# Butterfly matmuls with two PSUM banks a side, preparatory work moved into the setup, and the fill of seven sweeps dealt out anew

## The chip, the cores and the metric

The kernel runs on all 8 cores of one Trainium2 chip, one batch element on each, as the same program with no exchange between cores. The metric is the device time of the slowest core in microseconds (us).

## The reference

A stack of four layers with 512 tokens and 128 features for each batch element. Only layer 0 is touched by the change:

```
x  = L0_attn_u
xn = layernorm(x)
s  = mixer(xn)                # Mamba-like scan whose normed output y feeds back into its own inputs
g  = silu(experts(xn))        # 8 experts 128 -> 512 -> 128, each token goes to one of them
x  = x + s * g
# mixer, one step
xBC = silu(xBC_t + y_prev @ W_rxbc.T);  dt = softplus(silu(dt_t + y_prev @ W_rdt.T) + dt_bias)
state = state * exp(dt*A) + dt * x * B;  y = (state * C).sum(-1) + D * x
y = rmsnorm(y * silu(z)) * norm_w
```

Layer 3 has a feed-forward network whose weights are products of "butterfly" stages (`butterfly(h, up_weights, 512)`, and the same with `down_weights`). These products depend on weights alone and are formed in layer 0's setup.

## The kernel before

Features lie on the 128 partitions and tokens in the free dimension. Each engine has its own hand-written instruction order; semaphores connect them. TensorE shows as PE, VectorE as DVE, ScalarE as ACT, GpSimd as POOL, SyncE's DMA queue as SP.

**Setup** (`setup_stage`). It norms the input, projects it to six blocks (`project`, moved by ScalarE's `projected`), runs the convolution taps (VectorE), finds the expert of each token (affinities `aff_mm`, key transposes `pick_mm`, `pickT`, and a broadcast through DRAM into `xe`), computes coefficients (`ct_mm`, `coefT`), and two `bias_row` matmuls for layer 3. Between these steps stand 14 groups of butterfly blocks: 7 inner steps k of two sides, UP and DOWN, and 4 blocks b in each; group g is k = g // 2, side = g % 2. For each block, an engine makes a scaled swap matrix (`make_mats`: ScalarE for UP, GpSimd for DOWN, in `mats`, shown as l_GM in the trace), TensorE multiplies the state with it into PSUM (`mix`, L247), and VectorE adds the scaled old state (`move`, L255). `mats` has two buffers a side, so a group's matrices wait for the mixes of step k - 2. The PSUM banks of the mixes are 5, 6 and 7 in turn, and block n waits for the move of block n - 3.

**Sweeps** (`recurrence`). The feedback is solved by seven sweeps over all tokens: two in bf16 (k = 0, 1; the first has no feedback) and five in fp32 (k = 2 to 6). The feedback weight matrix `w_r` has three bf16 parts; part 1 and 2 are what the former ones leave over. Sweeps 0 and 1 use one part, sweeps 2 and 3 three, sweeps 4 to 6 two. A sweep on TensorE is: `feed_back(0)`, dt matmul (L699), `feed_back(1)`, small matmuls on lda (L707, L708), decay matmuls (`log_decays`, L716, four), bT (L680 or L679 x3), G (L729), xT (L680 x8), chunk states (L745), own_chunks and past_chunks (L769, L778), and for each half a mean square (L785). VectorE's part of the chunk is: dt chain up to lda (L979), four additions (L983), the small copy (L991), Gm, dtxe and dtx, states and GM (L1011 to L1023), and for each half skip, past part and gating (L1044), then the feedback (L1053, L1055, L1059). ScalarE squares (L914) and does Ln and Exp (L917, L919) of each half.

**Fill.** The experts are 68 units of matmuls (L653, L655, L661): 4 blocks of 9 up units (8 experts and a bias), then 32 down units. `FILL` says how many stand at each place of a sweep on TensorE: head (behind feed_back(1)), cross (behind the last decay matmul), own (between the halves), tail (behind past_chunks(1)), after (between the mean squares). `filled` has ScalarE apply Relu (L862) when a block of up units is complete. The expert inputs `xe[e]` are the broadcast choice times the scaled norm (`hidden_input` on ScalarE, `picked_input` L815 on GpSimd).

In setup, SyncE loads all weights in the order of the program; the last two (`w1`, `w2`, 2 MB each) stand ahead of the wait for `pickT`. The later layers' loads follow the first sweep's wait for `rest`.

## Time and profile before

| what | us |
|---|---|
| median of three runs (512.69, 514.39, 542.93) | 514.39 |
| the profiled execution | 513.35 |
| its span on the slowest core (core 4) | 511.4 |
| spans of the eight cores | 505.2 to 511.4 |
| core 4: setup's last instruction ends | 62.52 |
| core 4: seven sweeps | 63.74 to 261.73 |
| core 4: TensorE, VectorE, ScalarE, GpSimd busy | 427.9, 345.2, 295.1, 188.7 |

Times within the span are read from the start of the first instruction on core 4. The profiled execution's own time is 1.95 us more than its span.

### The profile page before, as it was taken

To read this page: it belongs to the slowest core of one execution; us is meant where nothing else is said; L and a number is where in the kernel's file an instruction comes from. 1 tells how busy PE (TensorE), PEld (TensorE's weight loads), DVE (VectorE), ACT (ScalarE), POOL (GpSimd) and SP (SyncE) were. 2 spreads that over 40 slices of the span, in tenths; PEclk is the share of its full clock that TensorE was granted. 3 is DMA by queue.
4 is the path that set the end of the run, shared out by engine and by line. 5 is a ranking of instruction groups with operands and counts; after the bars stand their busy time and mean duration, and the time that the engine had idled before them with its cause. 6 is when DMAs were issued, how large, how long until landed. Compare 5 with 4: busy or idle time off the path is not lost. (4 is left out here: it accounts for less than half of the span.)

```text
span 511.4 us, 8611 instructions; the slowest of 8 cores (505.2 to 511.4 us)
## 1 busy us (share of the span) xinstructions
PE 427.9 (84%) x2874; PEld 266.6 (52%) x2874; DVE 345.2 (68%) x920; ACT 295.1 (58%) x681; POOL 188.7 (37%) x211
## 2 busy tenths in 40 slices
PE   3768757879999898998965687799999968899994
PEld 2545633436666566665732345444666343577772
DVE  3594659585656778696965645467888144999994
ACT  4251873545526262626344255648999265899993
POOL 3213188212106061423306600170850013899950
PEclk9586857999999999999966879898999988999997
DMA  7942000830000000000003673166310003600000
GB/s 196 269 154 106 5 1 1 275 110 0 1 1 0 3 0 1 0 2 1 1 0 67 223 196 139 38 156 136 66 24 2 1 10 97 140 1 4 1 3 21
DMA packets 15025, 31.39 MB, mean 61 GB/s; under 512 B 4884, under 2 KB 9316, under 8 KB 14180
## 3 DMA queue, kind: packets, MB, share of 16 engines
q1 hardware_dynamic: 14980, 30.82, 21.8%
q8 instruction: 25, 0.41, 0.4%
q14 instruction: 20, 0.16, 0.1%
HBM read 28.84 MB, written 1.97 MB: 60 GB/s over the span
## 5 line engine op out<-in xcount | busy, mean ns | idle before, releaser
L1655 ACT ACTIVATE l_sc<-l_sc,l_nmax 128x512 f32<-128x512 f32 (+3 forms) x128 | 81.0, 636 | 6.2 <-DVE l_nmax L1720 5.9
L1720 DVE CUSTOM_DVE_ANT_0 l_sc<-bank,l_gb 128x512 f32<-128x512 f32 (+3 forms) x128 | 71.8, 585 | 7.4 <-PE bank L1597 6.7
L1604 PE MATMUL bank<-ident,l_sc 128*128 128x128 f32 x416 | 69.9, 282 | 5.1 <-ACT l_sc L1655 3.9
L1604 PEld LDWEIGHTS bank<-ident,l_sc 128*128 128x128 f32 x416 | 48.6, 142 | 25.9 <-ACT l_sc L1655 22.0
L1688 POOL TENSOR_TENSOR l_gb<-l_position_bias,l_gate 128x512 f32<-128x512 f32 x56 | 58.0, 1061 | 7.9 <-DVE l_nmax L1720 7.8
L834 POOL TENSOR_TENSOR l_lda_upto<-l_upto,l_lda 128x512 f32<-128x512 f32 x20 | 20.2, 1040 | 102.5 <-DVE l_lda L979 102.5
L1597 PE MATMUL bank<-k_stack,q_stack 96*128 96x512 bf16 (+3 forms) x128 | 43.2, 348 | 0.3 <-DMA k_stack<-l_parts_dram_k 0.3
L1584 DVE COPY l_PT<-bank 128x512 f32<-128x512 f32 (+3 forms) x64 | 37.7, 588 | 3.5 <-PE bank L1604 3.0
L653 PE MATMUL bank<-l_xe,l_position_bias 128*128 128x512 f32 x64 | 33.4, 655 | 0.0
L1582 ACT ACTIVATE l_PT<-bank 128x512 f32<-128x512 f32 (+3 forms) x64 | 32.0, 500 | 0.0
L1614 PE MATMUL bank<-l_PT,l_vm 128*32 128x128 f32 x832 | 29.6, 278 | 1.8 <-DVE l_PT L1584 1.8
L1498 POOL MEMSET l_vm<- 128x2048 f32 x2 | 3.6, 1809 | 71.8 <-POOLq L43 71.8
L661 PE MATMUL bank<-l_position_bias 128*128 128x512 f32 x64 | 30.1, 593 | 0.0
L236 POOL TENSOR_TENSOR l_GM<-l_act,l_coef 128x128 f32<-128x128 f32 x28 | 12.0, 449 | 38.3 <-PE bank L247 30.3
L914 ACT ACTIVATE l_t<-l_g 128x512 f32<-128x512 f32 (+1 forms) x14 | 8.7, 622 | 29.3 <-DVE l_g L1044 29.3
L688 PE MATMUL bank<-l_Yb,l_w_r 128*128 128x256 bf16 x208 | 24.7, 273 | 0.0
L1655 ACT ACTIVATION_READ_ACCUMULATOR l_sc<-l_sc,l_nmax 128x1 f32 x128 | 24.7, 193 | 0.0
L1614 PEld LDWEIGHTS bank<-l_PT,l_vm 128*32 128x32 f32 x832 | 20.9, 110 | 7.2 <-ACT l_PT L1582 4.0
L1023 DVE TENSOR_TENSOR l_GM<-l_decay,l_Gm 128x512 f32<-128x512 f32 (+1 forms) x28 | 23.5, 838 | 0.0
L1677 POOL TENSOR_TENSOR l_gb<-w_rel,w_slope 128x512 f32<-128x512 f32 x16 | 16.2, 1040 | 15.4 <-DVE l_nmax L1720 15.3
L688 PEld LDWEIGHTS bank<-l_Yb,l_w_r 128*128 128x128 bf16 x208 | 19.6, 98 | 3.1 <-DVE l_Yb L1059 0.8
L247 PE MATMUL bank<-l_g,l_GM 128*128 128x129 f32 x56 | 11.7, 354 | 9.3 <-ACT l_GM L234 3.8
(389 smaller groups left out, 959.3 us busy)
## 6 DMA issues: line engine op xcount, KB each, us to landing
l_position_bias<-l_bias_rows_dram SPq DMA_DIRECT2D x16, 448.0 KB, 6.6
l_position_bias<-in_w SPq DMA_DIRECT2D x2, 2048.0 KB
l_xe<-moe_pick SPq DMA_DIRECT2D x1, 2048.0 KB, 8.9
l_position_bias<-moe_coef SPq DMA_DIRECT2D x1, 2048.0 KB, 9.7
l_share<-l_share_dram SPq DMA_DIRECT2D x4, 512.0 KB, 6.2
q_stack<-l_parts_dram_q SPq DMA_DIRECT2D x2, 864.0 KB
k_stack<-l_parts_dram_k SPq DMA_DIRECT2D x6, 288.0 KB
l_parts_dram_q<-l_parts SPq DMA_DIRECT2D x6, 128.0 KB, 1.7
```

The source lines that it names most:

```text
L653: pe.matmul(bank[:, :], w["w1"][:, e, f * P:(f + 1) * P], w["xe"][:, e, :], start=(e == 0), stop=False)
L661: last = pe.matmul(ps[UP_BANKS[e % 2]][:, :], w["w2"][:, e, f, :], w["h"][:, f, :], start=(f == 0), stop=(f == FT - 1))
L688: last = pe.matmul(ps[n][:, HALVES[q]], w_r[:, part, h, p * P:(p + 1) * P], Yb[:, h, HALVES[q]], start=(h == 0 and part == 0), stop=(h == ...
L1023: dve.tensor_tensor(GM[:, c, :, :], decay[:, c, :, :], Gm[:, c, :][:, None, :].to_broadcast([P, NHM, P]), ALU.mult).then_inc(s["GM_done"], 1)
L1582: engine.activation(dst, src, ACT.Copy).then_inc(s["act_copied"], 1)
L1584: engine.tensor_copy(dst, src).then_inc(s[copier(n) + "_copied"], 1)
L1597: pe.matmul(ps[SCORE_BANKS[n % NBUF]][:, 0:k], stacks[0][:, g, c, i * P:(i + 1) * P], stacks[1][:, g, c, 0:k], start=True, stop=True).then ...
L1604: last = pe.transpose(ps[TURN_BANKS[n % NTURN]][:, j * P:(j + 1) * P], sc[:, n % RING_TILES, j * P:(j + 1) * P], mem["ident"][:, :])
L1614: last = pe.matmul(ps[OUT_BANK][cols, i * P:(i + 1) * P], vm[:, g, j, cols], PT[:, m % 2, c, j, :], start=False, stop=(g == GROUPS - 1 and ...
L1655: act.activation(sc[:, n % RING_TILES, 0:k], sc[:, n % RING_TILES, 0:k], ACT.Exp, scale=-1.0, bias=nmax[:, n:n + 1], accum_out=rsum[:, i, ...
L1688: pool.tensor_tensor(t["gb"][:, n % n_gate, :], bias(h, i), gate[:, i, h:h + 1].to_broadcast([P, NT]), ALU.mult).then_inc(s["pool_gated"], 1)
L1720: dve.tensor_tensor_reduce(sc[:, n % RING_TILES, 0:k], mem["ps"][SCORE_BANKS[n % NBUF]][:, 0:k], b, 1.0, 3e38, ALU.add, ALU.min, nmax[:, n ...
```

## The change

It gives each side of the butterfly two banks (UP 6 and 7, DOWN 4 and 5) with two blocks side by side in each. A mix then waits for the move of the pair in the step before, and a move for the mix of its pair. The mean and the coefficient transposes go from bank 4 to bank 3, where the affinities, key transposes and dt matmuls are; waits are added for that, and mix(1) and the third projection go ahead of steps they stood behind. ScalarE makes the DOWN matrices from step 3 on. The parts of `w_r` and the first four experts' inputs are made in the setup instead of sweep 0; the last 2 MB load is issued behind the broadcast of the choice. In the sweeps, bT, G and xT stand ahead of the decay matmuls or between them, mean_square(0) goes ahead of the fill, a place "fed" comes in behind feed_back(0), "after" goes, and `FILL` has new numbers: 15, 14, 12, 8, 7, 6 and 6 units instead of 12, 14, 11, 8, 8, 8 and 7.

```diff
-BUTTERFLY_BANKS = (5, 6, 7)
...
+BUTTERFLY_BANKS = ((6, 7), (4, 5))
...
-    MEAN_BANK, SMALL_BANK, ROW_BANK = 4, 3, 0
+    MEAN_BANK, SMALL_BANK, ROW_BANK = 3, 3, 0
...
+        ON_GPSIMD = 3
+
+        def mixed_at(side, b):
+            return ps[BUTTERFLY_BANKS[side][b // 2]][:, (b % 2) * (P + 1):(b % 2) * (P + 1) + width(side)]
+
+        def make_mats(engine, g, by_act):
             for n, k, side, b, st in butterfly_blocks(g):
...
-                if side == UP:
-                    engine.activation(dst, swap[:, st, :], ACT.Copy, scale=scale).then_inc(s["crossed_up"], 1)
+                if by_act:
+                    engine.activation(dst, swap[:, st, :], ACT.Copy, scale=scale).then_inc(s["crossed_up" if side == UP else "crossed_late"], 1)
                 else:
                     engine.tensor_tensor(dst, swap[:, st, :], scale.to_broadcast([P, P]), ALU.mult).then_inc(s["crossed_down"], 1)
...
-                pe.wait_ge(s[crossed[side]], FT3 * k + b + 1)
-                if n >= len(BUTTERFLY_BANKS):
-                    pe.wait_ge(s["moved"], n - len(BUTTERFLY_BANKS) + 1)
+                if side == DOWN and k >= ON_GPSIMD:
+                    pe.wait_ge(s["crossed_late"], FT3 * (k - ON_GPSIMD) + b + 1)
+                else:
+                    pe.wait_ge(s["crossed_up" if side == UP else "crossed_down"], FT3 * k + b + 1)
                 if k:
-                    pe.wait_ge(s["moved"], block_of(k - 1, side, b) + 1)
+                    pe.wait_ge(s["moved"], block_of(k - 1, side, b | 1) + 1)
                 elif side == DOWN:
                     pe.wait_ge(s["across"], 2 * FT3)
-                pe.matmul(ps[BUTTERFLY_BANKS[n % 3]][:, 0:width(side)], mats[:, 2 * (k % 2) + side, b, :], (up if side == UP else down)[:, b, 0:width(side)],
+                pe.matmul(mixed_at(side, b), mats[:, 2 * (k % 2) + side, b, :], (up if side == UP else down)[:, b, 0:width(side)],
                           start=True, stop=True).then_inc(s["mixed"], 1)
...
-                dve.wait_ge(s["mixed"], n + 1)
+                dve.wait_ge(s["mixed"], block_of(k, side, b | 1) + 1)
                 dve.scalar_tensor_tensor(new[:, b, 0:width(side)], state[:, b, 0:width(side)], coef[:, side, OWN, st, b:b + 1],
-                                         ps[BUTTERFLY_BANKS[n % 3]][:, 0:width(side)], ALU.mult, ALU.add).then_inc(s["moved"], 1)
+                                         mixed_at(side, b), ALU.mult, ALU.add).then_inc(s["moved"], 1)
...
-            for dst, src in w["loads"][MIX_FIRST:]:
+            for dst, src in w["loads"][MIX_FIRST:-1]:
                 sp.dma_start(dst, src).then_inc(signal["experts_loaded"], 16)
             pick_dram = nc.dram_tensor("moe_pick", (NE, TOK), F32, kind="Internal").ap()
             sp.wait_ge(signal["pick_done"], 1)
             sp.dma_start(pick_dram, w["pickT"][:, :]).then_inc(signal["pick_stored"], 16)
             sp.wait_ge(signal["pick_stored"], 16)
             sp.dma_start(w["xe"][:, :, :], pick_dram.partition_broadcast(P)).then_inc(signal["pick_spread"], 16)
+            for dst, src in w["loads"][-1:]:
+                sp.dma_start(dst, src).then_inc(signal["experts_loaded"], 16)
             sp.wait_ge(signal["ct_done"], 1)
             sp.dma_start(w["coef_dram"], w["coefT"][:, :]).then_inc(signal["stored"], 16)
...
-            make_mats(pool, 5)
-            for g in range(7, GROUPS_OF_BLOCKS, 2):
-                make_mats(pool, g)
+            make_mats(pool, 5, False)
+            pool.wait_ge(s["r_parts"], 1)
+            pool.tensor_tensor(w_raw, w_raw, m["w_r"][:, 0, :, :], ALU.subtract).then_inc(s["r_parts"], 1)
             pool.wait_ge(s["ident_loaded"], 16)
             pool.wait_ge(s["set"], 3)
             starting_weights(pool, m, start)
+            pool.wait_ge(s["r_parts"], 3)
+            pool.tensor_tensor(m["w_r"][:, 2, :, :], w_raw, m["w_r"][:, 1, :, :], ALU.subtract).then_inc(signal["rest"], 1)
+            pool.wait_ge(signal["pick_spread"], 16)
+            for e in range(FT):
+                pool.wait_ge(signal["t_ready"], e + 1)
+                pool.tensor_tensor(w["xe"][:, e, :], w["xe"][:, e, :], w["h"][:, e, :], ALU.mult).then_inc(signal["xe_done"], 1)
...
             mix(pe, 0)
             pe.wait_ge(s["n_out"], 2)
             pe.matmul(ps[MEAN_BANK][:, :], mem["ones_mean"][:, :], xn[:, :], start=True, stop=True).then_inc(s["ln_mm"], 1)
+            mix(pe, 1)
             pe.wait_ge(signal["moe_loaded"], 16 * MIX_FIRST)
+            pe.wait_ge(s["ln_c"], 1)
             for t in range(CK):
                 last = pe.matmul(ps[SMALL_BANK][:, t * NE:(t + 1) * NE], xn[:, t * P:(t + 1) * P], w["cent"][:, :], start=True, stop=True)
             last.then_inc(s["aff_mm"], 1)
-            mix(pe, 1)
             pe.wait_ge(s["in_loaded"], 48)
             project(0)
             project(1)
             mix(pe, 2)
             pe.wait_ge(s["ln_sq"], 1)
+            pe.wait_ge(s["a1"], 1)
             pe.matmul(ps[MEAN_BANK][:, :], mem["ones_mean"][:, :], w["sq"], start=True, stop=True).then_inc(s["ln_mm"], 1)
+            project(2)
+            mix(pe, 3)
             pe.wait_ge(s["oh"], 1)
+            pe.wait_ge(s["ln_ln"], 1)
             pe.wait_ge(s["ident_loaded"], 16)
             for t in range(CK):
                 last = pe.transpose(ps[SMALL_BANK][0:NE, t * P:(t + 1) * P], key[:, t, :], mem["ident"][:, :])
             last.then_inc(s["pick_mm"], 1)
-            project(2)
-            mix(pe, 3)
             project(3)
             mix(pe, 4)
             project(4)
             mix(pe, 5)
             project(5)
             pe.wait_ge(s["coef_done"], 1)
-            pe.wait_ge(s["ln_ln"], 1)
+            pe.wait_ge(signal["pick_done"], 1)
             for t in range(CK):
                 last = pe.transpose(ps[MEAN_BANK][0:NE, t * P:(t + 1) * P], coef_e[:, t, :], mem["ident"][:, :])
             last.then_inc(s["ct_mm"], 1)
             bias_row(0)
             mix(pe, 6)
-            pe.wait_ge(signal["pick_done"], 1)
+            pe.wait_ge(signal["ct_done"], 1)
             pe.wait_ge(s["mixer_loaded"], LOADED)
             for c in range(CK):
                 last = pe.matmul(ps[SMALL_BANK][:, c * NHM:(c + 1) * NHM], xn[:, c * P:(c + 1) * P], w_dt[:, :], start=True, stop=True)
...
-            make_mats(act, 6)
+            make_mats(act, 6, True)
+            make_mats(act, 7, True)
+            act.wait_ge(s["scaled"], 2)
+            for h in range(2):
+                last = act.activation(m["w_r"][:, 0, h, :], w_raw[:, h, :], ACT.Copy)
+            last.then_inc(s["r_parts"], 1)
+            act.wait_ge(s["xh_done"], 1)
+            for e in range(FT):
+                hidden_input(act, w, e).then_inc(signal["t_ready"], 1)
             act.wait_ge(s["mixer_loaded"], LOADED)
             act.activation(m["a_neg"][:, :], m["a_neg"][:, :], ACT.Exp).then_inc(s["expd"], 1)
             act.wait_ge(s["ct_mm"], 1)
             act.activation(w["coefT"][:, :], ps[MEAN_BANK][0:NE, :], ACT.Copy).then_inc(signal["ct_done"], 1)
             row_moved(0)
-            make_mats(act, 8)
+            make_mats(act, 8, True)
+            make_mats(act, 9, True)
             row_moved(1)
-            act.wait_ge(s["scaled"], 2)
-            for h in range(2):
-                act.activation(m["w_r"][:, 0, h, :], w_raw[:, h, :], ACT.Copy)
-            make_mats(act, 10)
-            act.wait_ge(s["xh_done"], 1)
-            for e in range(FT):
-                hidden_input(act, w, e).then_inc(signal["t_ready"], 1)
-            make_mats(act, 12)
+            act.wait_ge(s["r_parts"], 2)
+            act.activation(m["w_r"][:, 1, :, :], w_raw, ACT.Copy).then_inc(s["r_parts"], 1)
+            for g in range(10, GROUPS_OF_BLOCKS):
+                make_mats(act, g, True)
             act.preload_act_table_set("silu_and_others")
             for j in range(2):
                 act.wait_ge(s["projected"], 5 + j)
...
-FILL = {0: dict(cross=1, own=4, tail=4, after=3), 1: dict(head=3, cross=2, own=3, tail=4, after=2), 2: dict(head=3, cross=2, own=1, tail=4, after=1),
-        3: dict(head=3, cross=1, own=1, tail=3), 4: dict(head=3, cross=1, own=1, tail=3), 5: dict(head=3, cross=1, own=1, tail=3), 6: dict(head=3, cross=1, tail=3)}
-PLACES = ("head", "cross", "own", "tail", "after")
+FILL = {0: dict(cross=4, own=5, tail=6), 1: dict(fed=1, head=3, cross=3, own=4, tail=3), 2: dict(fed=1, head=3, cross=2, own=3, tail=3),
+        3: dict(fed=1, head=2, cross=1, own=2, tail=2), 4: dict(fed=1, head=2, cross=1, own=1, tail=2), 5: dict(fed=1, head=2, own=1, tail=2),
+        6: dict(head=2, cross=1, own=1, tail=2)}
+PLACES = ("fed", "head", "cross", "own", "tail")
...
-                sp.wait_ge(s["rest"], 2)
+                sp.wait_ge(routed["rest"], 1)
...
                     feed_back(0)
+                    fill(k, "fed")
                     if k:
                         need(pe, "fed_back", k - 1, 2)
...
-                log_decays(0)
-                log_decays(1)
-
                 need(pe, "act_done", k, 1)
                 need(pe, "small_moved", k, 1)
                 for c in range(CK - 1):
@@ -728,6 +747,7 @@
                 for c in range(CK):
                     last = pe.matmul(ps[5][:, chunk(c)], av[:, B_T, chunk(c)], av[:, C_T, chunk(c)], start=True, stop=True)
                 last.then_inc(s["g_mm"], 1)
+                log_decays(0)
...
                     for c in range(CK):
                         last = turn(xT_bank(c)[:, j * P:(j + 1) * P], av[:, X_T[j], chunk(c)])
                 last.then_inc(s["xT_mm"], 1)
+                log_decays(1)
                 log_decays(2)
                 log_decays(3)
                 fill(k, "cross")
@@ -790,9 +811,8 @@
                 fill(k, "own")
                 own_chunks(1)
                 past_chunks(1)
+                mean_square(0)
                 fill(k, "tail")
-                mean_square(0)
-                fill(k, "after")
                 mean_square(1)
...
                 if w is not None and k == 0:
-                    pool.wait_ge(routed["pick_spread"], 16)
-                    for e in range(FT):
-                        picked_input(e)
-                    pool.tensor_tensor(w_raw, w_raw, w_r[:, 0, :, :], ALU.subtract).then_inc(s["rest"], 1)
                     for e in range(FT, NE):
                         picked_input(e)
-                    pool.wait_ge(s["mid"], 1)
-                    pool.wait_ge(s["rest"], 1)
-                    pool.tensor_tensor(w_r[:, 2, :, :], w_raw, w_r[:, 1, :, :], ALU.subtract).then_inc(s["rest"], 1)
...
+                filled(k, "fed")
...
                     act.activation(t1[:, :, cols], g[:, :, cols], ACT.Square).then_inc(s["sq_done"], 1)
-                    filled(k, "after" if q else "tail")
                     need(act, "ms_mm", k, q + 1)
                     act.activation(rs[:, cols], ps[4 + q][:, 0:HALF], ACT.Ln, bias=mem["eps"][:, 0:1], scale=1.0 / DI).then_inc(s["ln_done"], 1)
                     need(act, "ln_done", k, q + 1)
                     act.activation(rs[:, cols], rs[:, cols], ACT.Exp, scale=-0.5).then_inc(s["rs_done"], 1)
+                filled(k, "tail")
```

## Rows read from the trace of the kernel before

**Rows 1.** Page, part 1: busy us, share, instructions of each engine
```profile
PE 427.9 (84%) x2874; PEld 266.6 (52%) x2874; DVE 345.2 (68%) x920; ACT 295.1 (58%) x681; POOL 188.7 (37%) x211
```

**Rows 2.** Order in time, TensorE, setup: start us, us, instructions [idle before, releaser]
```profile
14.38 0.77 PE L247 MATMUL bank<-l_g,l_GM 128*128 128x129 f32 x2 [2.91 <-DVE l_g L255]
14.94 1.92 PE L341 MATMUL bank<-xa,ones_mean 128*128 128x512 f32 x2
...
29.32 1.06 PE L356 MATMUL bank<-ident,l_key 128*8 128x128 f32 x4
...
31.49 1.33 PE L247 MATMUL bank<-l_rs,l_GM 128*128 128x128 f32 x8
...
46.58 1.71 PE L375 MATMUL bank<-l_w_dt,xa 128*128 128x4 f32 x8
...
50.13 1.89 PE L332 MATMUL bank<-l_E,l_rel_embed 40*16 40x512 f32 x2
```

**Rows 3.** Stretches: length, busy us, PEclk (granted clock), DMA share, GB/s
```profile
32.00:34.00 2.00, 1.96 (x12) 1.32 (x12) 1.92 (x8) 1.24 (x3) 1.42 (x4) 1.00 0.06 12
52.00:54.00 2.00, 2.00 (x10) 2.00 (x10) 1.05 (x3) 1.95 (x5) 0.00 (x0) 0.50 0.20 33
...
74.00:76.00 2.00, 1.60 (x10) 0.99 (x8) 1.34 (x2) 0.94 (x3) 2.00 (x3) 0.64 0.00 0
```

**Rows 4.** Order in time, ScalarE, end of setup
```profile
42.99 0.59 ACT L420 ACTIVATE l_coefT<-bank 8x512 f32<-8x512 f32 x1 [6.74 <-PE bank L368]
...
54.75 2.91 ACT L513 ACTIVATE l_position_bias<-ln_xc,l_ln_b,l_ln_g 128x512 f32<-128x512 f32 x4
57.57 1.26 ACT L234 ACTIVATE l_GM<-l_act,l_coef 128x128 f32<-128x128 f32 x4
...
61.24 1.28 ACT L436 ACT_TABLE_LOAD   x1
```

**Rows 5.** Order in time, TensorE, sweep 4
```profile
214.56 0.49 PE L680 MATMUL bank<-ident,l_act 128*128 128x128 f32 x3
...
216.65 1.88 PE L716 MATMUL bank<-l_lda_upto,l_after 128*128 128x512 f32 x4
...
231.64 1.13 PE L785 MATMUL bank<-l_t,ones 128*128 128x256 f32 x4 [1.53 <-ACT l_t L914]
...
235.24 0.36 PE L699 MATMUL bank<-l_w_rdt,l_Yb 128*128 128x8 bf16 x8 [0.72 <-DVE l_Yb L1059]
```

**Rows 6.** Order in time, VectorE, sweep 4
```profile
213.36 0.18 DVE L991 COPY l_small<-bank 128x32 f32<-128x32 f32 x1
...
228.95 0.69 DVE L1044 TENSOR_TENSOR l_g<-l_g,l_zs 128x512 f32<-128x512 f32 x1
```

**Rows 7.** Order in time, ScalarE, sweep 4
```profile
230.97 0.61 ACT L914 ACTIVATE l_t<-l_g 128x512 f32<-128x512 f32 x1
```

**Rows 8.** Order in time, GpSimd, setup and sweep 0
```profile
31.95 1.47 POOL L236 TENSOR_TENSOR l_GM<-l_act,l_coef 128x128 f32<-128x128 f32 x4 [9.67 <-PE bank L247]
...
70.95 4.94 POOL L815 TENSOR_TENSOR l_xe<-l_xe,l_position_bias 128x512 f32<-128x512 f32 x4
75.84 2.58 POOL L844 TENSOR_TENSOR l_position_bias<-l_position_bias,l_w_r 128x1024 f32<-128x1024 f32 x1
```

**Rows 9.** Order in time, VectorE, setup, sweep 0 and sweep 1
```profile
31.91 1.29 DVE L255 SCALAR_TENSOR_TENSOR l_rs<-l_rs,l_coef,bank 128x128 f32<-128x128 f32 x4 [0.20 <-PE bank L247]
...
78.62 1.75 DVE L1023 TENSOR_TENSOR l_GM<-l_decay,l_Gm 128x512 bf16<-128x512 f32 x1
...
107.51 0.68 DVE L1023 TENSOR_TENSOR l_GM<-l_decay,l_Gm 128x512 bf16<-128x512 f32 x1
```

**Rows 10.** Order in time, TensorE, sweep 0 and start of sweep 1
```profile
72.27 2.07 PE L653 MATMUL bank<-l_xe,l_position_bias 128*128 128x512 f32 x2
...
96.19 0.35 PE L699 MATMUL bank<-l_w_rdt,l_Yb 128*128 128x4 bf16 x8 [0.87 <-DVE l_Yb L1053]
```

**Rows 11.** Order in time, TensorE, behind the last sweep
```profile
261.06 3.78 PE L804 MATMUL bank<-l_g,l_w_out 128*128 128x512 f32 x4 [1.74 <-DVE l_g L1055]
```

More of the change, by code:

```diff
@@ L397, in _ @@
             act.wait_ge(s["swap_loaded"], 16)
-            make_mats(act, 0)
-            make_mats(act, 2)
+            make_mats(act, 0, True)
+            make_mats(act, 2, True)
             act.wait_ge(s["ln_c"], 1)
@@ L406, in _ @@
             projected(1)
-            make_mats(act, 4)
+            make_mats(act, 4, True)
             act.wait_ge(s["ln_mm"], 2)
@@ L828, in add_expert @@
                 pool.tensor_tensor(w["gff"][:, :], (w["gff"] if e else w["xn"])[:, :], w["tmp"][e % 2], ALU.add).then_inc(s["summed"], 1)
-            w_raw, w_r = (w["cbc"][:, 0:2, :], sweeps[0]["w_r"]) if w is not None else (None, None)
             for k, m in enumerate(sweeps):
@@ L902, in sweep @@
                         hidden_input(act, w, e).then_inc(routed["t_ready"], 1)
-                    act.wait_ge(s["rest"], 1)
-                    act.activation(sweeps[0]["w_r"][:, 1, :, :], w["cbc"][:, 0:2, :], ACT.Copy).then_inc(s["mid"], 1)
                     for e in range(FT + 2, NE):
-                        act.wait_ge(s["xe_done"], e - 1)
+                        act.wait_ge(routed["xe_done"], e - 1)
                         hidden_input(act, w, e).then_inc(routed["t_ready"], 1)
```

17 lines of the change are left out of this document (7 added, 10 removed).

## The prediction

> **What bounds the kernel now.** The page comes first [rows 1]: TensorE has the most busy work, 84% of the span, but its granted clock dips early on. So it is a question by stage. The change reaches only layer 0: setup (0 to 62.5 us) and seven sweeps (to about 262). I read each engine in order of time, and then what ended each wait.
>
> In the setup no engine is full. TensorE stood 2.91 us before block 3 of the first butterfly group until VectorE had moved block 0, because three banks turn round [rows 2]. From 42 to 54 us it is never idle but at clock 0.50 [rows 3], with bias rows and dt matmuls ahead of the last mixes. ScalarE ends the stage: mats at 57.57, then a table, two Silu, a table until 62.52 [rows 4].
>
> In sweeps 3 to 5 (sweep 4 is shown) TensorE is busy but for two stalls, 1.53 and 0.72 us [rows 5]. Both lie in the tail: ScalarE squares the second half only at 230.97, 1.4 us after VectorE has gated it (229.6), since it first does Ln and Exp of the first half, which wait for a mean square queued behind three units of fill [rows 6, 7]. In sweep 0 VectorE is slowed: GpSimd multiplies from 70.95 to 87.1 [rows 8], and one GM takes 1.75 us, the next sweep's 0.68 [rows 9].
>
> **Setup.** Two banks a side, a block pair in each, take that wait away. What is late next is TensorE's own queue. It starts the mean at 14.0 and can run without a gap to the key transposes. At half clock a matmul instruction of 512 columns takes 0.8 to 0.96 us, eight butterfly instructions 2.0; at full clock 0.43 and 1.2 [rows 2, 5]. Mean 1.9, mix(1) 2.1, affinities 1.7 (eight short matmuls, like the dt matmuls), two projections 3.2: 22.9. Then mix, mean square, one projection, mix and transposes: 1.2 + 1.0 + 0.9 + 1.2 + 0.9 at full clock, 2.0 + 1.9 + 1.6 + 2.0 + 1.1 at half. So transposes end at 28.1 to 31.5; before at 30.4 [rows 2]. I take 29.5. The shared bank 3 adds three waits to TensorE's order: affinities behind the centring (mix(1) hides it; 0.7 us if not), mean square behind a1 (long done), and the dt matmuls behind coefT. Only the last hurts: mix(7), bias_row(1) and all later mixes are queued behind it, and VectorE's moves wait for those.
>
> ScalarE, counted from the transposes: pickT 0.6, two projections 2.5, mats 6 and 7 2.3 (1.17 for four blocks, end to end), first part of the weights 1.0, four hidden inputs 2.8, a_neg and coefT 0.8: coefT at +10.1 [rows 4]. Then TensorE at half clock does dt 1.7, mix(7) 2.0, bias_row(1) 1.8 (+15.5) [rows 2]; ScalarE the row's copy and the second part 1.5, mats 10 to 13 4.7, table, Silus, table 3.7: +25.4, at full clock +23.1. VectorE's last moves come at about +26. The four mats groups that GpSimd loses cost ScalarE 4.7 in all, on the path. GpSimd: second subtraction 2.6 at +17, then four input products, 4.9 alone [rows 8] and up to 5.8 beside VectorE: +24.6 to +25.5, beside ScalarE. Do products slow VectorE's moves? Four moves beside GpSimd's mats at 31.95 kept their 0.32 each [rows 8, 9], so I book nothing. If the four products slowed them as they slow GM, by 0.6 on some 8 moves, 5 us would be lost. The last 2 MB load now leaves the SP queue at about 34, behind pick's broadcast (8.9 us for 2 MB): landed by 52, wanted after 56, free. The stage ends at 55.5 instead of 62.5: **−7 us**; ends −3 (31.5 and +27.5 with all mixes at half clock) and −11.
>
> **Sweep 0.** The chunk states now stand behind four cross units instead of one. A unit took 1.87 at half clock, 0.86 at full, and the clock rose at about 75.4: 1.7 units at half, 2.3 at full, chunk states 3.3 later than 74.1 [rows 3, 10]. In return two GM and the decayed state between them run at full speed again; the other two and theirs still meet products 4 to 7 [rows 8, 9]. Five own units wait for these products one by one (done +10 after the chunk state). Then mean square, six units, mean square, Ln, Exp, feedback: dt matmuls at chunk state +19.0, before +22.05 (96.19 less 74.14 [rows 10]). That is **+0.3**, up to +2.5 if TensorE is at half clock between the products; I take **+1.0**.
>
> **Sweep 1.** A third cross unit 0.86 and hidden(1) before the Silus 0.5: +1.4; tail −0.3, since feedback with three weight parts follows a fed unit. **+1.1.** **Sweep 2.** hidden(2) leaves the head (−0.5) and head no longer holds a bias unit, but own has two units more, of which about 1.0 isn't covered by VectorE's first half; tail −1.3, with a third tail unit giving 0.6 back: **−0.2**.
>
> **Sweeps 3 to 5.** TensorE's bT matmuls now stand first, and they need VectorE's small copy, which ends at 213.54 [rows 6]. Before, two decay matmuls and fill hid that; now everything on TensorE is queued behind it, and head, one unit shorter, ends about 1.5 us before. From the copy: bT, G, xT 2.1 (214.56 to 216.65), four decay matmuls 3.45 (1.72 for two), a cross unit 0.86: chunk states at +6.45, before +5.7 [rows 5]. **+0.75** in sweep 4, −0.1 in sweep 5 (no cross unit), 0 in sweep 3, whose feedback was longer. One more own unit (sweep 3) still ends just before VectorE asks for the half. Tail: Square at once after gating 0.66, then mean square, as two units fit in before it: 0.72 after gating instead of 2.08 (231.64 less 229.56), **−1.36** [rows 5 to 7]. The fed unit, 0.86, lies in the 0.72 stall. So −1.1, −0.6 and −1.7 (one expert's sum fewer beside GM).
>
> **Sweep 6.** Chunk states +0.8, tail −0.45: **+0.35**. After it nothing changes; the later loads start with sweep 0 instead of at 87 us and are wanted at 275.
>
> Sweeps: +1.0 +1.1 −0.2 −1.1 −0.6 −1.7 +0.35 = −1.2, with the clocks −4 to +4. Total −8.2. The profiled execution took 513.35 (span 511.4 and 1.95 around it), so 505.1; it lay 1.0 below the median shown. Forecast **505 us**, 0.982 of the median; about 2% either way is what a measurement here can tell from no change.
>
> **Rivals.** (a) *Setup at half clock, 511.* TensorE falls behind at coefT and stays at 0.50, as at 42 to 54 [rows 3]: setup −3.5, sweep 0 +1.5 more. For: the clock fell after the stalls of 2 us here. Against: fewer stalls than before. 0.20.
> (b) *Setup at full clock, 499.* Work packed from 14.0 lifts the clock early: setup −11, sweeps −3. For: 1.00 at 32 to 34 [rows 3]. 0.18.
> (c) *The banks weren't what the setup waits for, 513.* The engines' order sets it anyway, and removed waits come back behind bank 3, or products slow the moves. Against: ScalarE stood 6.74 us before coefT [rows 4], idle that its new work fills. 0.08.
> (d) *Slower, 537.* The new stalls, 1.5 at the small copy and 0.9 before the first mean square, drop the clock in each full sweep. From bT to the cross unit 6.4 us would take 12.8: five times 6.4 is +32, less 8. It decides where two such stalls follow within a few microseconds of work. For: after stalls of 1.53 and 1.74 the output matmuls took 3.78 for four, 0.93 each, twice the full-clock figure [rows 11]. Against: 1.53 and 0.72 left full speed in sweeps 3 to 5, decay matmuls 0.43 each [rows 5]. 0.07.
> The Trainium skill (TensorE: Matmul & The Clock Gate, A second HAM failure mode) says that short idles between groups of matmuls can make the clock swing between its levels. By it (d) would be the result, 537; in sweeps 3 to 5 of before the trace does not agree, at the end of sweep 6 it does.
> Forecast itself: 0.47, with 501 to 509 around it.
>
> **How the numbers follow.** The range 498 to 514 takes in (a), (b), (c) and leaves out (d) and the far ends. Faster by over 2% (below about 504): (b) and 0.45 of the forecast's share, 0.39. Slower by over 2%: 0.06. Within: 0.55.
>
> **What would show it.** Setup: no wait before block 3; ScalarE's last table ends near 55; a TensorE stall before the dt matmuls. Sweep 0: GM twice near 0.7, twice near 1.7, chunk states 3 later. Sweeps 3 to 5: a stall of 1.5 before bT, none of 1.53 before the second mean square, periods of 26 to 27 instead of 27.4, granted clock 1.00. It is wrong if setup's end hangs on something other than coefT and bias_row(1), or if the clock differs.

## The result, and the profile after

| | before | changed |
|---|---|---|
| median | 514.0 (4 runs) | 509.13 (508.7 to 509.98, 4 runs) |
| ratio to before, 95% interval | | 0.990 (0.988 to 0.993) |
| the same in a later session | 513.78 | 505.76; 0.985 (0.982 to 0.988) |
| mean span of the eight cores | 508.9 | 503.5; later session 501.2 |

The change makes the kernel 1.0 to 1.5% faster. Both intervals leave out 1, but the gain is under the 2% that the forecast names as the least that can be told from no change here. In some executions the cores of one or both dies run at a lower granted clock and take some per cent longer, so a median below that mixes both kinds gives no verdict. Below, times are from the profiled executions. Three measures carry the comparison, each a mean over eight cores. The **start** is ScalarE's first Exp of sweep 0, right behind the setup. The **length of a sweep** runs from its dt matmuls to the next sweep's (sweep 0 from the start, sweep 6 to the output matmul). The **mean span** is over the whole kernel.

| kernel | start | sweep 0 | 1 | 2 | 3 | 4 | 5 | 6 | mean span |
|---|---|---|---|---|---|---|---|---|---|
| before | 60.7 | 32.2 | 25.3 | 30.7 | 28.3 | 27.4 | 27.4 | 25.8 | 508.9 |
| changed | 51.95 | 33.2 | 28.2 | 30.9 | 27.3 | 27.5 | 26.8 | 27.0 | 503.5 |
| changed, again (e10) | 50.8 | 32.6 | 29.0 | 30.9 | 27.3 | 28.3 | 26.2 | 27.6 | 501.2 |

So 8.75 us came in the setup and 3.9 went again in the sweeps. Behind layer 0 nothing moved (251.2 us before, 250.6 changed).

The page's first part, core 7, answers to [rows 1]: TensorE is as busy as before, ScalarE 6 us more, VectorE and GpSimd 7 less each.
```profile
PE 430.4 (85%) x2874; PEld 267.3 (53%) x2874; DVE 337.8 (66%) x920; ACT 300.9 (59%) x697; POOL 182.1 (36%) x195
```
**Setup.** TensorE in order of time, core 7, against [rows 2]: block 3 of the first group no longer waits (eight instructions run as one group at 10.07), and the key transposes come at 26.48 instead of 29.32. The new stall of 2.06 before the dt matmuls is there.
```profile
10.07 2.06 PE L251 MATMUL bank<-l_g,l_GM 128*128 128x129 f32 x8 [1.40 <-DMA l_g<-in_l_up]
...
26.48 0.60 PE L373 MATMUL bank<-ident,l_key 128*8 128x128 f32 x4
...
36.84 1.74 PE L390 MATMUL bank<-l_w_dt,xa 128*128 128x4 f32 x8 [2.06 <-ACT l_coefT L443]
...
40.85 1.89 PE L344 MATMUL bank<-l_E,l_rel_embed 40*16 40x512 f32 x2
```
ScalarE there, against [rows 4]: coefT 6.8 us earlier, a wait of 3.16 for the second bias row, the last table load until 52.70 instead of 62.52.
```profile
36.22 0.57 ACT L443 ACTIVATE l_coefT<-bank 8x512 f32<-8x512 f32 x1
...
42.78 0.59 ACT L406 ACTIVATE l_t<-bank 16x512 f32<-16x512 f32 x1 [3.16 <-PE bank L344]
...
51.42 1.28 ACT L456 ACT_TABLE_LOAD   x1
```
**Sweep 4** on core 7, against [rows 5]: the new stall before bT, 1.64, and a stall of 0.52 before the first mean square. The second mean square, at 197.97, stands without a wait, 0.72 us after VectorE has gated the half (197.25), where it was 2.08 before.
```profile
180.52 0.52 PE L701 MATMUL bank<-ident,l_act 128*128 128x128 f32 x3 [1.64 <-DVE l_small L1001]
180.88 1.06 PE L748 MATMUL bank<-l_act 128*128 128x128 f32 x8
181.77 1.02 PE L738 MATMUL bank<-l_lda_upto,l_after 128*128 128x512 f32 x2
...
195.06 1.13 PE L806 MATMUL bank<-l_t,ones 128*128 128x256 f32 x4 [0.52 <-ACT l_t L924]
...
197.97 1.13 PE L806 MATMUL bank<-l_t,ones 128*128 128x256 f32 x4
```
```profile
196.56 0.69 DVE L1054 TENSOR_TENSOR l_g<-l_g,l_zs 128x512 f32<-128x512 f32 x1
```
The same instructions on core 1, where two decay matmul instructions take 1.91 instead of 1.02, and its stretches (the third number from the end is the granted clock): behind the stall it is at 0.50, 1.2 GHz, for over 2 us. Sweep 4 took 28.54 us on this core, 26.88 on core 7.
```profile
174.65 0.52 PE L701 MATMUL bank<-ident,l_act 128*128 128x128 f32 x3 [1.64 <-DVE l_small L1001]
175.00 1.66 PE L748 MATMUL bank<-l_act 128*128 128x128 f32 x8
176.45 1.91 PE L738 MATMUL bank<-l_lda_upto,l_after 128*128 128x512 f32 x2
```
```profile
174.00:176.00 2.00, 1.35 (x9) 0.82 0.00 0
176.00:178.00 2.00, 2.00 (x6) 0.50 0.00 0
178.00:180.00 2.00, 2.00 (x11) 0.82 0.00 0
```
This **drop** costs 1.67 us each time in sweeps 4 to 6. In the changed kernel three cores have it in sweep 4, four in sweep 5, four in sweep 6, and five have one of 2.6 to 3.5 in sweep 1; before, none in sweeps 1 to 6. In the second profiled execution of the same kernel (e10) seven cores dropped in sweep 4, one in 5, seven in 6. In neither did a core drop in two of these sweeps in a row.

**Sweep 0** on core 0, TensorE: the own units wait for GpSimd's products (0.61, 0.55), then run at 0.50, six instructions in 5.49 us.
```profile
67.14 1.13 PE L674 MATMUL bank<-l_xe,l_position_bias 128*128 128x512 f32 x2 [0.61 <-POOL l_xe L834]
68.81 5.49 PE L674 MATMUL bank<-l_xe,l_position_bias 128*128 128x512 f32 x6 [0.55 <-POOL l_xe L834]
```

### The profile page after: what moved, and what is told of

The parts are those of the page before. It is cut to its first block and busy times, and to the rows that moved or that the text cites. A ratio compares the mean times of both kernels' runs of the same rounds, so it can differ in the third digit from the quotient of the medians.

```text
span 508.2 us, 8611 instructions; the slowest of 8 cores (499.6 to 508.2 us)
## 1 busy us (share of the span) xinstructions
PE 430.4 (85%) x2874; PEld 267.3 (53%) x2874; DVE 337.8 (66%) x920; ACT 300.9 (59%) x697; POOL 182.1 (36%) x195
## 5 line engine op out<-in xcount | busy, mean ns | idle before, releaser
L1614 PEld LDWEIGHTS bank<-ident,l_sc 128*128 128x128 f32 x416 | 48.5, 142 | 26.1 <-ACT l_sc L1665 22.2
L674 PE MATMUL bank<-l_xe,l_position_bias 128*128 128x512 f32 x64 | 36.3, 706 | 1.2 <-POOL l_xe L834 1.2
L682 PE MATMUL bank<-l_position_bias 128*128 128x512 f32 x64 | 30.9, 594 | 0.0
L924 ACT ACTIVATE l_t<-l_g 128x512 f32<-128x512 f32 (+1 forms) x14 | 8.8, 631 | 26.8 <-DVE l_g L1054 26.4
L907 ACT ACTIVATE l_decay<-bank 128x512 f32<-128x512 f32 x28 | 16.3, 597 | 11.5 <-PE bank L738 11.5
L674 PEld LDWEIGHTS bank<-l_xe,l_position_bias 128*128 128x128 f32 x64 | 13.4, 222 | 16.5 <-issue 12.4
L1033 DVE TENSOR_TENSOR l_GM<-l_decay,l_Gm 128x512 f32<-128x512 f32 (+1 forms) x28 | 21.0, 749 | 0.0
```

What stands on the lines that cost most here:

```text
L674: pe.matmul(bank[:, :], w["w1"][:, e, f * P:(f + 1) * P], w["xe"][:, e, :], start=(e == 0), stop=False)
L682: last = pe.matmul(ps[UP_BANKS[e % 2]][:, :], w["w2"][:, e, f, :], w["h"][:, f, :], start=(f == 0), stop=(f == FT - 1))
L1033: dve.tensor_tensor(GM[:, c, :, :], decay[:, c, :, :], Gm[:, c, :][:, None, :].to_broadcast([P, NHM, P]), ALU.mult).then_inc(s["GM_done"], 1)
L1614: last = pe.transpose(ps[TURN_BANKS[n % NTURN]][:, j * P:(j + 1) * P], sc[:, n % RING_TILES, j * P:(j + 1) * P], mem["ident"][:, :])
```

## The experiments

There were twelve runs; e10 is the changed kernel again, in the first table. Each row is the same measure as above; medians of a session are compared within it (before: 520.94 for e1 to e4, 518.52 for e5 to e8, 513.78 for e9 to e11, 513.99 for e12). In the profiles of e2, e3 and e6 four cores, in that of e5 two, ran the last layer at a mean clock of 0.81 and ended some 10 us after the others, so neither mean spans nor medians there follow layer 0. Ratios to before were measured for e2 (0.984, 0.972 to 0.996), e5 (1.015, 0.996 to 1.034), e9 (0.967, 0.964 to 0.971) and e12; those of e2 and e5 leave open whether the difference reaches 2%. For the others the reading goes by the lengths of start and sweeps.

| kernel | start | sweep 0 | 1 | 2 | 3 | 4 | 5 | 6 | mean span | median |
|---|---|---|---|---|---|---|---|---|---|---|
| e1 decays first | 51.7 | 32.9 | 28.9 | 30.3 | 26.2 | 26.1 | 25.3 | 25.4 | 497.1 | 509.57 |
| e2 fill in head | 51.95 | 33.2 | 25.6 | 30.0 | 26.5 | 26.5 | 26.5 | 25.7 | 500.4 | 508.87 |
| e3 setup only | 51.2 | 26.8 | 26.6 | 30.75 | 28.3 | 27.4 | 27.4 | 25.8 | 499.9 | 507.33 |
| e4 mean square ahead | 52.1 | 31.0 | 27.0 | 30.6 | 27.2 | 26.6 | 26.6 | 25.9 | 496.6 | 505.06 |
| e5 three banks | 62.85 | 32.8 | 28.2 | 30.9 | 27.3 | 27.9 | 26.0 | 27.4 | 514.8 | 520.87 |
| e6 row before mix | 49.3 | 33.0 | 26.4 | 30.9 | 27.3 | 27.9 | 26.0 | 27.6 | 504.0 | 507.10 |
| e7 stall filled | 52.25 | 33.3 | 27.5 | 31.4 | 27.4 | 26.9 | 26.0 | 26.1 | 496.6 | 506.14 |
| e8 sweep 0 as before | 51.2 | 26.75 | 27.4 | 30.9 | 26.4 | 26.4 | 26.4 | 25.65 | 490.9 | 501.13 |
| e9 parts together | 48.2 | 27.0 | 28.1 | 32.0 | 26.2 | 26.1 | 25.3 | 25.4 | 488.9 | 497.09 |
| e11 banks alone | 52.1 | 31.6 | 26.5 | 30.75 | 28.3 | 27.4 | 27.4 | 25.8 | 502.1 | 508.51 (lower of 2) |
| e12 unit before decays | 49.3 | 27.1 | 25.3 | 32.0 | 26.2 | 26.1 | 25.3 | 25.4 | 485.9 | 491.47 |

**e1, decays first.** The changed kernel with two decay matmuls back ahead of bT.
```diff
+                log_decays(0)
+                log_decays(1)
...
                 need(pe, "act_done", k, 1)
...
-                log_decays(0)
...
-                log_decays(1)
```


> The changed kernel with one thing undone: decay matmuls 0 and 1 stand ahead of bT again, 2 and 3 behind xT; fill, setup and mean squares as changed. Theory A (the new order costs twice: bT stands behind VectorE's small copy with 1.65 us of empty TensorE, and the pair of empty stretches drops the clock in some sweeps of some cores, 1.67 us each in sweeps 4 to 6 and 2.65 in sweep 1): the two decay matmuls fill the stall, chunk states come 1.5 us earlier, sweeps 3 to 6 take 25 to 26 us on every core instead of 26.0 to 28.5, no sweep shows the drop; some 10 us less than the changed kernel, ratio to before about 0.970. Rival B (the drop comes from the stretch before the first mean square, and bT's order is neutral as Gm comes earlier): sweeps keep their two values 1.67 apart, ratio 0.985 to 0.992. Rival C (decay matmuls only wait for GpSimd in the same gap): no change, 0.990.

No core dropped in sweeps 2 to 6, and each of these is also 0.6 to 1.0 us shorter than an undisturbed one of the changed kernel. So moving bT ahead cost twice: in the queue and in the clock. Two things missed: sweep 1 kept its drop on six cores, and the mean span fell by 6.4 us, not by some 10.

**e2, fill in the head.** The changed kernel's order, but three and four units in the head instead of two.
```diff
...
-        3: dict(fed=1, head=2, cross=1, own=2, tail=2), 4: dict(fed=1, head=2, cross=1, own=1, tail=2), 5: dict(fed=1, head=2, own=1, tail=2),
...
+        3: dict(fed=1, head=3, own=1, tail=2), 4: dict(fed=1, head=4, own=1, tail=2), 5: dict(fed=1, head=4, tail=2),
...
```


> The changed kernel with its new order, but 68 units dealt otherwise from sweep 1 on: one to two more units in the head, where TensorE waits for the small copy, and none in cross from sweep 3 on. Theory A: the stall before bT shrinks from 1.65 to below 0.5, no clock drops in sweeps 3 to 6, chunk states 0.86 earlier in sweeps 3, 4 and 6: periods of 26.0 to 26.5, total 6 to 8 us below the changed kernel, ratio about 0.976. Rival B (the drop comes from the stretches in the tail): drops stay, ratio about 0.984. Rival C (VectorE, not TensorE, sets the chunk states): periods unchanged, ratio 0.990.

Again no drop, in sweeps 1 to 6: the stall before bT fell to 0.37 on core 0, and the seven sweeps took 193.9 us in the mean against 200.9. The order alone isn't what drops the clock here, the stall is. The ratio came at theory B's 0.984 all the same, as the part behind layer 0 took 3.9 us more.

**e3, setup only; e4, with the mean square ahead.** e3 has the changed setup with the sweeps' order and `FILL` of before; e4 adds mean_square(0) ahead of the tail's units.
```diff
-FILL = {0: dict(cross=4, own=5, tail=6), 1: dict(fed=1, head=3, cross=3, own=4, tail=3), 2: dict(fed=1, head=3, cross=2, own=3, tail=3),
...
+FILL = {0: dict(cross=1, own=4, tail=4, after=3), 1: dict(head=3, cross=2, own=3, tail=4, after=2), 2: dict(head=3, cross=2, own=1, tail=4, after=1),
...
```


> The changed setup with the sweeps' order and fill of before (the weight parts and four expert inputs stay in setup, bank pairs too). Theory A (the setup gained 8.8 us in the mean of the cores and the sweeps gave 3.9 back): sweeps 1 to 6 take 25.3, 30.7, 28.3, 27.4, 27.4 and 25.8 as before without drops, sweep 0 some 4 us less since VectorE meets fewer products and has one cross unit; ratio 0.975 to 0.983. Rival (the later stages lose what the setup gains): 0.990 as the whole change.

> The kernel of the setup-only run plus one part of the sweeps' change: the first mean square goes ahead of the tail's fill, whose units all follow it (7, 6, 5, 3, 3, 3 and 3); order of decay matmuls, head, cross and own as before. Theory A: second Square right after gating, but three units of 0.86 stand in 1.86 us, so the second mean square is 0.7 late: sweeps 3 to 6 gain 0.6 to 0.7 each, sweeps 0 to 2 lose 1 to 3 each by their long tails; sum about 0 to +3 us against setup only. No clock drop in sweeps 3 to 6, as only 0.9 us is empty. Rival B (the stretch before the first mean square is enough to drop the clock): periods with a second value 1.7 higher.

e3 showed the hidden sum: sweep 0 takes 26.8 us with its old numbers, as half of the inputs are ready, 5.4 less than before. The changed kernel's sweep 0, with its new numbers and with mean_square(0) ahead, gives all of that back and 1.0 more. e4 won 0.75 to 1.0 in each of sweeps 3 to 5 (booked for the tail: 1.36), nothing in sweep 6, and lost 4.3 in sweep 0. There mean_square(0) comes up before VectorE and ScalarE are ready; on core 0 TensorE waited 2.73 us for it and the clock was down from 74 to 78. On cores 1 and 7 it didn't fall, but rose from 0.50 only at 69 instead of 61 to 64, for which I have no cause.

e3 missed in sweep 1: 26.6 where 25.3 was expected. TensorE's instructions there are those of before, and so is the stall of 1.59 before the third decay matmul. But the clock fell behind it to 0.50 for some 3 us on all eight cores; before the change it did so on none (the first pair of lines, core 4), in e11, with the same order, on two.
```profile
104.38 0.86 PE L716 MATMUL bank<-l_lda_upto,l_start_after 128*128 128x512 bf16 x2 [1.59 <-ACT l_decay L895]
105.08 1.88 PE L653 MATMUL bank<-l_xe,l_position_bias 128*128 128x512 f32 x4
```
e3, core 0, with its stretch:
```profile
85.91 1.07 PE L736 MATMUL bank<-l_lda_upto,l_start_after 128*128 128x512 bf16 x2 [1.59 <-ACT l_decay L906]
86.78 3.14 PE L673 MATMUL bank<-l_xe,l_position_bias 128*128 128x512 f32 x4
```
```profile
86.00:88.00 2.00, 2.00 (x4) 0.50 0.01 4
```

**e5, three banks; e11, banks alone.** e5 takes the two banks a side out of the changed kernel, and with them the mean's move to bank 3 and mix(1)'s place ahead of the affinities; e11 puts the banks, with the changed setup's whole order and waits on TensorE, into the kernel before.
```diff
-BUTTERFLY_BANKS = ((6, 7), (4, 5))
+BUTTERFLY_BANKS = (5, 6, 7)
...
```


> The changed kernel with three butterfly banks in turn (and the mean in bank 4, the affinities ahead of mix(1), as before the change); everything else of the change stays. Changed kernel: first ScalarE Exp of sweep 0, which stands right behind the setup, at 50.6 to 53.6 us by core, mean 51.95; key transposes end at 27.1. Theory A (the banks were the first wait, and what they save pulls everything behind forward): the stall of 2 to 3 us before block 3 is back, key transposes end at 29.5 to 30.5, and the Exp comes 2.5 to 4 us later, mean 54.5 to 56. Theory B (rival c: the order of work and the spread of inputs and weights did it, the banks nothing): Exp at 51.3 to 52.7 in the mean.

> The kernel before the change with the two banks a side and TensorE's order and waits of the changed setup, and nothing else: all of DOWN's mats on GpSimd, feedback weights and inputs where they were, sweeps as before. Kernel before: first Exp at 60.7 in the mean. Theory A (the banks were the wait, and alone they do what the whole setup change did): first Exp at 51 to 54. Theory B (the banks lift the first half, but GpSimd's mats and the weights' order hold the second, so both halves of the change are needed): key transposes at 27 to 28, first Exp at 55 to 58. Theory C (shared bank 3 gives it back): 59 to 61.

TensorE of e5, core 4: the last block of each of the first six groups stands again, 1.2 to 3.7 us, 2.40 in the first. The profile names other releasers for some, but each of the lines below starts 0.44 or 0.48 us after VectorE began the move that frees the bank (12.31, 35.23, 40.96). The start comes at 62.85, where theory A expected 54.5 to 56: 10.9 after the changed kernel and 2.1 after the kernel before. Without the banks the spread work didn't help the start.
```profile
12.79 0.77 PE L253 MATMUL bank<-l_g,l_GM 128*128 128x129 f32 x2 [2.40 <-DVE l_g L261]
...
35.67 0.46 PE L253 MATMUL bank<-l_g,l_GM 128*128 128x129 f32 x2 [2.62 <-ACT l_GM L237]
...
41.40 0.77 PE L253 MATMUL bank<-l_rs,l_GM 128*128 128x128 f32 x2 [3.73 <-issue]
```
The kernel before has the same waits, which the prediction read in the first group alone. On core 4 they are 2.91 there and the four below, 10.1 us in all, each ended by the move of the group's first block.
```profile
21.03 0.77 PE L247 MATMUL bank<-l_rs,l_GM 128*128 128x128 f32 x2 [1.19 <-POOL l_GM L236]
...
27.34 0.47 PE L247 MATMUL bank<-l_g,l_GM 128*128 128x129 f32 x2 [1.88 <-ACT l_GM L234]
...
36.31 0.46 PE L247 MATMUL bank<-l_g,l_GM 128*128 128x129 f32 x2 [1.96 <-ACT l_GM L234]
...
40.45 0.46 PE L247 MATMUL bank<-l_rs,l_GM 128*128 128x128 f32 x2 [2.16 <-POOL l_GM L236]
```
e11 starts at 52.1; the changed setup, in eight executions, at 50.8 to 52.25. The banks with TensorE's order bring the gain of the setup; what ScalarE's new mats, weight parts and inputs add to it, or cost, is within the scatter of 1.45 us. The inputs pay in sweep 0: 31.6 in e11, 26.8 in e3. The banks without the order weren't run; the order without the banks is most of e5. Sweeps 1 to 6 keep their old lengths, but for two cores in sweep 1. Its lower run, 508.51, and its mean span, 502.1, are near those of the whole change, 509.1 and 503.5.

**e6, bias_row(1) ahead of mix(7).**
```diff
+            bias_row(1)
             mix(pe, 7)
-            bias_row(1)
```


> The changed kernel with bias_row(1) ahead of mix(7) on TensorE instead of behind it. Theory A (ScalarE's chain over the second bias row sets the end of the setup): its wait of 3.16 us for that row falls to 1.0 to 1.3, and as VectorE's last move ends at 51.6, only 1.1 us ahead of ScalarE's last table, the stage ends 0.6 to 1.1 us earlier, Exp at 50.9 to 51.4 in the mean instead of 51.95. Theory B (TensorE's mixes and VectorE's moves set it, or the clock): Exp at 51.7 to 52.5, mix(7) and the moves of that group 1.9 later.

The wait fell from 3.17 to 0.95 on core 4, and the start came at 49.3, in e9 and e12 at 48.2 and 49.3, 1.5 us or more ahead of any of the eight executions without it. That is more than theory A gave: I took VectorE's moves at 51.6 for a bound of their own, but they wait for TensorE's last mixes, and these ended earlier too, at 47.3 on core 4 (49.3 in the changed kernel).

**e7, the stall filled.** The most direct test: ten matmuls of no use in the stall before bT, nothing else moved.
```diff
+                if k:
+                    for i in range(10):
+                        pe.matmul(ps[5][:, 0:HALF], w_r[:, 0, 0, 0:P], Yb[:, 0, HALVES[1]], start=True, stop=True)
```


> The changed kernel with ten extra matmuls of 256 columns, whose result nobody reads, ahead of the bT matmuls in sweeps 1 to 6, so that TensorE computes for 1.3 of the 1.65 us in which it waits there for VectorE's small copy. The extra matmuls are the only thing added; nothing of the computation changes. Changed kernel: in sweeps 1, 4, 5 and 6 three to five of the eight cores took 1.67 us more (2.65 in sweep 1) with the granted clock at 0.50 for a stretch, 3.9 us on a core in all against the undisturbed 195.7 and the 1.3 saved. Theory A (that stall, a new one of the change, is what drops the clock): no core shows a drop in sweeps 2 to 6, their lengths are 30.9, 27.3, 26.9, 26.0, 26.1 on all eight, and the mean core is 2.5 to 4 us shorter than in the changed kernel (about 500). Theory B (the drops come from other stalls, 0.52 before the first mean square or 1.5 before the decay matmuls, or fall by chance whatever the stall): as many cores drop in sweeps 4 to 6 as before, mean core 503 or, if the extra matmuls push bT back, longer.

TensorE of e7, core 0, sweep 4: the filler, a stall of 0.54 that is left, and decay matmuls at 1.02; its stretches are at 1.00.
```profile
178.28 1.25 PE L743 MATMUL bank<-l_Yb,l_w_r 128*128 128x256 bf16 x10
180.07 0.52 PE L701 MATMUL bank<-ident,l_act 128*128 128x128 f32 x3 [0.54 <-DVE l_small L1004]
180.43 1.06 PE L751 MATMUL bank<-l_act 128*128 128x128 f32 x8
181.32 1.02 PE L738 MATMUL bank<-l_lda_upto,l_after 128*128 128x512 f32 x2
```
```profile
178.00:180.00 2.00, 1.54 (x15) 1.00 0.00 0
180.00:182.00 2.00, 1.93 (x13) 1.00 0.03 8
```
Sweeps 4, 5 and 6 took 26.9, 26.0 and 26.1 on all eight cores: theory A. The added work cost 0.5 in sweep 2 and 0.1 in sweep 3; still the seven sweeps took 198.7 us in the mean against 200.9 and 201.9. The rest of the lower mean span lies behind layer 0 (245.7 us instead of 250.6) and isn't the filler's. Five cores still dropped in sweep 1, by 1.7; there a second stall, 1.50 before the third decay matmul, was left.

**e8, sweep 0 as before, decays first; e9, together with e6.** e8 gives sweep 0 its old units and tail (mean_square(0) behind four units) and spreads the rest over sweeps 1 to 6. e9 adds bias_row(1) ahead of mix(7) and takes the changed kernel's places from sweep 3 on.
```diff
+FILL = {0: dict(cross=1, own=4, tail=4, after=3), 1: dict(fed=1, head=4, cross=2, own=4, tail=4), 2: dict(fed=1, head=3, cross=2, own=3, tail=4),
...
-                mean_square(0)
+                if k:
+                    mean_square(0)
                 fill(k, "tail")
+                if k == 0:
+                    mean_square(0)
+                    fill(k, "after")
```


> The changed kernel with two decay matmuls back ahead of bT in every sweep, sweep 0 with its units and its tail as before the change (cross 1, own 4, tail 4, mean square, 3, mean square), and the units that this frees spread over sweeps 1 to 6 (15, 13, 7, 8, 7, 6). Theory A (four cross units and five own ones at half clock cost sweep 0 some 5 us against what setup-only showed, 26.8 instead of 32 to 34): sweep 0 lasts 26.5 to 27.5 on all cores, sweeps 1 to 6 25.6 to 26.5, 30.3, 26.3, 26.2, 25.4, 25.6, from the first Exp to the output matmul 186 to 188 instead of 200.9, mean core 490 to 493, time 499 to 502. Theory B (26.8 was the clock's moment of rising in that one kernel, not the order): sweep 0 at 30 to 33, mean core 495 to 498, time 503 to 506.

> The last two results together: decay matmuls first, sweep 0 as before the change, bias_row(1) ahead of mix(7), and units spread 15, 14, 8, 7, 6, 6 over sweeps 1 to 6, with the changed kernel's places from sweep 3 on. Theory A (the parts add up: what each showed alone lies on TensorE's path in a different stretch): setup as with the row moved (first Exp at 49.3 in the mean), sweep 0 26.8, sweeps 1 to 6 26.5, 31.4, 26.3, 26.1, 25.3, 25.4: mean core 487 to 489, time 496 to 499. Theory B (the start of a sweep sets the clock, and an earlier setup takes it back in sweep 0): sweep 0 at 29 to 31, mean core 490 to 492, time 500 to 503.

Theory A in both: sweep 0 is 26.75 and 27.0. Both missed in sweep 1: four and five cores dropped, which took 1.1 and 1.8 in the mean.

**e10, the changed kernel again** is in the first table.

> The changed kernel unchanged, as the control beside the others on this chip. Theory A (the stall before bT drops the clock on a part of the cores, in any run of this order): at least two of the eight cores lose 1.67 us in one or more of sweeps 4 to 6; mean core 501 to 505; first Exp at 51 to 53 in the mean. Theory B (the drops of the first profile were a chance of that one execution): no drop in sweeps 4 to 6, mean core 498 to 500.

Theory A, with 15 drops in sweeps 4 to 6; mean core 501.2. The start, 50.8, lies just below its 51 to 53.

**e12, a unit before the decays.** e9 with one of sweep 1's two cross units ahead of its third decay matmul ("half-second" in the expectation is half a microsecond).
```diff
-        1: dict(fed=1, head=4, cross=2, own=4, tail=4)
+        1: dict(fed=1, head=4, mid=1, cross=1, own=4, tail=4)
...
+                fill(k, "mid")
                 log_decays(2)
```


> The best version so far with one of the two cross units of sweep 1 moved ahead of its third decay matmul, where TensorE stands 1.59 us for ScalarE's Exp; nothing else differs. In the best version sweep 1 took 26.3 us on three cores and 28.5 to 29.4 on five, with the clock down after that stall. Theory A (the stall lowers the clock there, as the one before bT did): with 0.7 of it left no core drops, sweep 1 is 25.4 to 26.3 on all eight, mean core 1.5 to 2.5 us shorter (486 to 487), time 494 to 496. Theory B (the drop comes from the half-second of waits for VectorE behind the chunk states, or what happened in sweep 0): four or more cores still take 28 or more, time 496 to 499.

TensorE of e9, core 0: behind the stall of 1.59 the bias unit takes 1.78 and the next unit 2.08.
```profile
82.71 0.86 PE L738 MATMUL bank<-l_lda_upto,l_start_after 128*128 128x512 bf16 x2 [1.59 <-ACT l_decay L912]
83.50 1.78 PE L676 MATMUL bank<-l_pickT,l_b 8*128 8x512 f32 x2
85.20 2.08 PE L674 MATMUL bank<-l_xe,l_position_bias 128*128 128x512 f32 x2
```
e12, core 2: the bias unit in the stall, 0.54 of it left, and the unit behind it in 1.04.
```profile
84.82 1.12 PE L676 MATMUL bank<-l_pickT,l_b 8*128 8x512 f32 x2
86.49 0.86 PE L738 MATMUL bank<-l_lda_upto,l_start_after 128*128 128x512 bf16 x2 [0.54 <-ACT l_decay L913]
87.19 1.04 PE L674 MATMUL bank<-l_xe,l_position_bias 128*128 128x512 f32 x2
```
Sweep 1 took 25.2 on seven cores, 26.2 on one: theory A. Of the 2.8 us won in the mean over e9, 1.8 are the drops, and 1.0 is the stall that the unit fills on every core. Median 491.47, below the 494 to 496 expected; ratio 0.955 (0.951 to 0.959): faster than before by 22.5 us, and than the changed kernel by 14 to 18.

## Why the prediction was right or wrong

I forecast 505.0; the kernel took 509.1, and 505.8 in the later session. That the second figure is so near is partly luck. In its profile the start came 9.9 us earlier than before, where I booked 7, the sweeps took 4.9 more, where I booked 1.2 less, and the part behind layer 0, where I booked nothing, 2.7 less.

- **Setup, −7 booked, −8.75 measured.** On core 7, counted from the transposes, coefT ended at +9.7 (booked +10.1), the stage at +25.6 (+25.4), the moves at +24.5 (about +26), and four moves took 1.12 beside the products, so these didn't slow them. The transposes themselves ended at 27.1, on the other cores at 24.1 to 26.3, all below my range of 28.1 to 31.5. Two things lie behind that. From about 23 to 34 the matmuls ran at the full-clock times, two of 512 columns in 1.02 and eight butterfly instructions in 1.05 to 1.2, which is rival (b)'s mechanism in part. And I booked the bank's wait for the first group alone, while TensorE of before stands for the bank in five of the first six groups. Rival (c) is refuted: e11, with the banks and TensorE's order, has all of the gain, e5 none.
- **What the end of the setup hangs on** was named rightly: coefT, bias_row(1), then ScalarE's chain. From ScalarE's start on that row to the end of its last table load it is 9.90 to 9.93 us on every core of the changed kernel and of e6, and 10.47 to 10.49 before and in e11. So the stage ends when the row comes: at 49.0 in the mean before, 41.15 changed, 40.45 in e11, 38.5 in e6. What I had not seen is how little ScalarE's new work ahead of the row matters: it waits 3.18 for the row in the changed kernel, and 6.56 in e11, where it has less to do, for a row that comes 0.7 earlier. Moving the row won 1.5 to 2.7 (e6). The two ends of that chain in e11, core 2:
```profile
39.31 0.59 ACT L395 ACTIVATE l_t<-bank 16x512 f32<-16x512 f32 x1 [6.57 <-PE bank L333]
...
48.51 1.28 ACT L440 ACT_TABLE_LOAD   x1
```
- **Sweep 0, +1.0 booked, +1.0 measured** (+0.5 in e10), but the sum hides its terms. The chunk states came 2.8 us later in the mean (booked 3.3), the dt matmuls 1.8 sooner behind them (booked 3.05). GM came as forecast, 0.68, 0.69, 1.43 and 1.75. I had not seen that with the old numbers the sweep would take 5.4 less (e3, e8); the new numbers and the mean square ahead take 6.4 back: 3.1 ahead of the chunk states, where the four cross units stand, and 3.4 behind them. On core 0 TensorE reaches the own units before GpSimd has made their inputs, waits twice and goes to 0.50. e4 had the old cross and own units and lost 4.3, all behind the chunk states, by the mean square's place; no run has the new units without that place, so the 3.4 aren't divided between the two.
- **Sweeps 1 to 6 without drops** were +1.2, +0.2, −1.0, −0.5, −1.4 and +0.3 where I booked +1.1, −0.2, −1.1, −0.6, −1.7 and +0.35. The cost of the queue at bT and the gain in the tail were sized about right: in sweep 4 the chunk states stand 1.0 us later behind the dt matmuls (booked 0.75), and the second mean square stands 0.72 us after gating, as booked.
- **The step that failed: "granted clock 1.00" in sweeps 3 to 5.** I priced rival (d) as all or nothing, 6.4 us in every sweep on every core, and gave it 0.07, as 1.53 and 0.72 had left full speed [rows 5]. The drop came, at 1.67 each, on some cores and in some sweeps. By the table it costs 1.8 + 0.6 + 0.8 + 0.8 = 4.1 in sweeps 1, 4, 5 and 6. With it the booked sum of −1.2 becomes +2.9; measured +3.9. The rule of the Trainium skill that I weighed (TensorE: Matmul & The Clock Gate, A second HAM failure mode), idles between groups of matmuls that make the clock swing, is borne out here by e7, but on part of the cores and at a quarter of the price that I drew from it.

Open is why some cores drop and others don't on the same instructions with the same stall of 1.64, and why the stalls of before, 1.53 before the second mean square in sweeps 3 to 6, never did it. What stood before and behind them differs, and no run varied that alone. Nor is it the stall and its neighbours alone: the one of 1.59 in sweep 1, with the same instructions around it, dropped the clock on none of eight cores before the change, on two in e11 and on all in e3. What came before it in setup and sweep 0 differs there, and the loads beside it too (DMA share 1.04 from 104 to 106 on core 4 before, 0.01 from 86 to 88 in e3, but 0.97 from 91 to 93 on core 6 of e11, which dropped). What decides isn't shown.
